# Side tasks of an attention unit moved from between its two chunks to behind the second

### Which function is being tuned?

```python
qkv = x @ w_qkv                                  # x: (16, 512, 128)
attn = softmax(q @ k^T / sqrt(8))                # per batch and head, 512 x 512
x = layernorm(x + (attn @ v) @ w_out)
# per expert: first 320 of the tokens that chose it; the rest take the fallback
x = layernorm(x + moe(x))
```

### What was edited?

All side tasks stand behind the unit's second chunk, ahead of the value product, in the program of TensorE and ScalarE and in the order of the ring. On VectorE a norm task's reciprocal comes after the unit's fourth maximum instead of the second, and the normalisation after the first maximum of the next unit instead of the third of its own.

```diff
--- before.py
+++ after.py
@@ -147,8 +147,7 @@
     for u in range(UNITS):
         n = GROUP * u
         task = [("misc", u)] if u in TASK else []
-        late = TASK.get(u, "").startswith("max")
-        RING += [("exp", n), ("exp", n + 1)] + ([] if late else task) + [("exp", n + 2), ("exp", n + 3)] + (task if late else [])
+        RING += [("exp", n), ("exp", n + 1), ("exp", n + 2), ("exp", n + 3)] + task
     assert len(RING) % RING_BANKS == 0
     exp_place = {i: p for p, (kind, i) in enumerate(RING) if kind == "exp"}
     task_place = {i: p for p, (kind, i) in enumerate(RING) if kind == "misc"}
@@ -500,10 +499,8 @@
                 task = TASK.get(u)
                 task = task if task is not None and has(task, b) else ""
                 chunk(b, c, u, 0, ahead)
-                if task and not task.startswith("max"):
-                    side_task(b, c, u, task)
                 chunk(b, c, u, 1, ahead)
-                if task.startswith("max"):
+                if task:
                     side_task(b, c, u, task)
                 if u > 0:
                     pv(b, c, u - 1)
@@ -618,10 +615,8 @@
                 task = TASK.get(u)
                 task = task if task is not None and has(task, b) else ""
                 exps(b, u, (0, 1))
-                if task and not task.startswith("max"):
-                    side_copy(b, c, u, task)
                 exps(b, u, (2, 3))
-                if task.startswith("max"):
+                if task:
                     side_copy(b, c, u, task)
                 if u % ST == 0 and u > 0:
                     e_raw(b, u // ST - 1, tasks_before(b, RAW_AFTER[u // ST - 1]))
@@ -725,13 +720,13 @@
                 for t in range(ST):
                     if ahead is not None:
                         maximum(ahead[0], ahead[2], u % 2 * 2 + t // 2, t % 2)
-                    if task.startswith("norm"):
-                        if t == 1:
-                            invert(count, task_bank(u))
-                        elif t == 2 and task == "norm3":
-                            normalise(b - 1, 1 - c, 3, task_bank(u))
-                        elif t == 2:
-                            normalise(b, c, int(task[-1]), task_bank(u))
+                    if task.startswith("norm") and t == ST - 1:
+                        invert(count, task_bank(u))
+                    if before.startswith("norm") and t == 0:
+                        if before == "norm3":
+                            normalise(b - 1, 1 - c, 3, task_bank(u - 1))
+                        else:
+                            normalise(b, c, int(before[-1]), task_bank(u - 1))
                     if before.startswith("max") and t < 2:
                         mb, half = (b + 1, 0) if before == "max0" else (b, 1)
                         if t == 0:
```

### What does the profiler show before the change?

The page is one execution under the profiler, slowest core; times in us unless marked ns, Lnnn a source line. Parts: engine busy times, 40 slices in busy tenths (PEclk is TensorE's granted clock), DMA queues, the critical chain, the costliest instruction groups (busy, mean ns, idle before and its releaser), DMA issues. The chain is left out here.

```text
span 1076.9 us, 19194 instructions
## 1 busy us (share of the span) xinstructions
PE 999.5 (93%) x7032; PEld 387.3 (36%) x7032; DVE 850.3 (79%) x1860; ACT 736.3 (68%) x1406; POOL 307.8 (29%) x310
## 2 busy tenths in 40 slices
PE   4799999999999999999999999999999877599994
PEld 1123333332333233233333233333322445477773
DVE  3798888989898988989898989889894679612176
ACT  2057878787887878787778878787878653043446
POOL 4102132130303031230303031321001003776588
PEclk9999999999999999999999999999999999789997
DMA  3824354526244343536253443535100454222255
GB/s 129 224 60 144 56 147 96 143 75 134 97 102 133 67 136 75 154 77 153 89 110 115 84 135 66 146 91 136 16 12 2 127 176 166 70 42 28 22 157 156
DMA packets 103213, 111.76 MB, mean 104 GB/s; under 512 B 14160, under 2 KB 88144, under 8 KB 103120
## 3 DMA queue, kind: packets, MB, share of 16 engines
q1 hardware_dynamic: 98128, 103.64, 36.3%
q0 software_dynamic: 4992, 6.90, 3.5%
HBM read 57.61 MB, written 52.10 MB: 102 GB/s over the span
## 5 line engine op out<-in xcount | busy, mean ns | idle before, releaser
L646 DVE TENSOR_REDUCE neg_max<-max_ps 128x1 f32<-128x512 f32 x1024 | 657.0, 679 | 102.4 <-PE max_ps L405 99.6
L531 ACT ACTIVATE probs<-ring_ps 128x512 f32<-128x512 f32 x1024 | 545.9, 601 | 140.6 <-PE ring_ps L423 140.4
L405 PE MATMUL max_ps<-k_main,q_main 64*128 64x512 bf16 x1024 | 387.9, 393 | 12.4 <-DMA k_tail<-qk_rows 6.0
L423 PE MATMUL ring_ps<-q_tail,k_tail 64*128 64x512 bf16 x1024 | 316.3, 379 | 1.0 <-DMA q_tail<-max_part 0.9
L413 PE MATMUL ring_ps<-q_main,k_main 64*128 64x512 bf16 x1024 | 312.1, 382 | 1.5 <-ACT probs L531 0.6
L434 PE MATMUL pv_ps<-probs,v_ones 128*32 128x512 f32 x2048 | 272.8, 605 | 0.8 <-ACT probs L531 0.8
L413 PEld LDWEIGHTS ring_ps<-q_main,k_main 64*128 64x128 bf16 x1024 | 67.5, 94 | 273.9 <-ACT probs L531 231.0
L405 PEld LDWEIGHTS max_ps<-k_main,q_main 64*128 64x128 bf16 x1024 | 95.9, 94 | 123.6 <-DVE neg_max L646 70.5
L291 POOL CAST part<-whole 128x512 bf16<-128x512 f32 x28 | 17.0, 606 | 370.2 <-ACT whole L547 370.2
L423 PEld LDWEIGHTS ring_ps<-q_tail,k_tail 64*128 64x128 bf16 x1024 | 95.4, 95 | 11.6 <-DMA q_tail<-max_part 2.1
L303 POOL TENSOR_TENSOR rstd<-moments,attn_minus_half 128x4 f32<-128x4 f32 x15 | 15.5, 1033 | 208.3 <-DVE moments L698 208.3
(11 more groups left out here) (176 smaller groups left out, 900.9 us busy)
## 6 DMA issues: line engine op xcount, KB each, us to landing
qk_rows<-part SPq DMA_DIRECT2D x96, 384.0 KB, 3.3
q_main<-qk_rows SPq DMA_DIRECT2D x64, 256.0 KB
k_main<-qk_rows SPq DMA_DIRECT2D x64, 256.0 KB
x_rows<-z SPq DMA_DIRECT2D x16, 272.0 KB, 3.3
x_stage<-in_L_attn_x POOLq DMA_DIRECT2D x16, 256.0 KB, 3.5
z<-in_L_attn_x SPq DMA_DIRECT2D x16, 256.0 KB, 5.6
sum_rows<-z SPq DMA_DIRECT2D x16, 256.0 KB, 4.3
z<-sum_rows SPq DMA_DIRECT2D x16, 256.0 KB, 5.1
```

What stands on the lines that cost most here:

```text
L405: nc.tensor.matmul(max_ps[:, n % BANKS, :], q_main[c][rows, pair, t * P:(t + 1) * P], k_main[c][rows, pair, :], start=True, stop=True).the ...
L423: nc.tensor.matmul(exp_bank(n), k_tail[c][rows_of(j % 2), 2 * g + j // 2, t * P:(t + 1) * P], q_tail[c][rows_of(j % 2), 2 * g + j // 2, :] ...
L531: nc.scalar.activation(probs[u % 2][:, j, :], exp_bank(n), ACT.Exp, scale=SCALE).then_inc(exp_done, 1)
L646: nc.vector.tensor_reduce(neg_max[pair // HP][:, parity_of(slot), pair % HP, t:t + 1], max_ps[:, n % BANKS, :], AX.X, ALU.max, negate=True ...
```

### How fast was the old version?

| | before |
|---|---|
| median of 3 runs | 1078.39 us (1078.21 to 1079.88) |
| the profiled execution | 1078.82 us |
| its span in the trace | 1076.9 us |
| TensorE matmul busy | 999.5 us, 93% |
| VectorE busy | 850.3 us, 79% |
| ScalarE busy | 736.3 us, 68% |
| GpSimd busy | 307.8 us, 29% |
| from 40 to 840 us (attention): PE, DVE, ACT busy | 790.33, 703.02, 623.56 us |

### What happened to the run time?

Slower: a run takes 2.4% more time than it did.

The changed kernel takes 1104.45 us (median of 4 runs, 1104.13 to 1104.67) against 1078.30 us for the kernel before (1077.30 to 1079.88): a ratio of 1.0241, 95% interval 1.0223 to 1.0259, so 26.15 us slower. The span of the profiled execution grew from 1076.9 to 1102.7 us.

A forecast was written before the change was run, and what follows sets the result against it. It took attention to be bound by TensorE, almost without a gap, with VectorE close behind limiting it through the maxima's three banks. 63 norm tasks x 0.42 = 26 us, taken as 21 after give-backs: 1099 us, 1084 to 1110 in 8 of 10.

The forecast's parts named there:

- the hold: Norm tasks' ring bank, freed after the next unit's first maximum: fourth exponent tile stops TensorE, 63 x 0.42 = 26 us.
- the give-back: Taken off the 26 us, leaving 21: VectorE holding TensorE anyway before units without a task, and the joined chunks.
- Joining the two chunks: Score products of attention units: ending the split saves at most a few hundredths of a microsecond per task.
- The stop, 0.42 us after each of four norm tasks: TensorE stands still 0.45 to 0.5 us at the next unit's fourth exponent tile; about 0.42 reach the chunk's end.
- a microsecond or two: Total that the joined chunks return over the attention stage, counted as a gain against the 26 us.
- Its way to the other side: Normalisation holds no ring; about 145 moved tasks each save 0.1 us: about 1064 us; faster by over 0.2%: chance 0.10.

### Why was the prediction nearly right, and where it was not?

The measured outcome is 26.15 us slower, 1078.30 to 1104.45 us. The main cause is that VectorE gives back the ring bank of a norm task one maximum too late. The side task's bank is claimed four places later. With the task behind the fourth exponent tile, that is the fourth tile of the next unit, and the changed VectorE order does one more maximum (0.645 us) before it normalises and releases. TensorE issues in order and stands still at that tile, which goes 1.38 us into its unit instead of 0.88. With the normalisation put straight behind the reciprocal, and every task left where the change put it, the kernel took 1086.43 us: 18.0 us of the 26.15 are this hold. (The two kernels ran in different sessions. Counted from the kernel before in each session, 1078.30 and 1079.74 us, it is 19.5 us; the spans of the two traces differ by 17.8.) With the hold made one maximum longer it took 1140.17 us, in one run. The direction, the main cause and its place were as predicted. The two terms of the sum, the hold and the give-back, were both off, in opposite ways.

**Joining the two chunks gives nothing.** The prediction read this from a unit without a task, where the last score product is held by the three banks of the maxima until 1.18 us. This was right for most units: those that hold xT, k and proj kept their length to 0.01 us.

**The stop, 0.42 us after each of four norm tasks, was too large a term.** Measured: the units after norm3, norm0 and norm2 took 0.41 us more each, the unit after norm1 0.22 us. In that last one TensorE was already waiting for VectorE, which computes statistics in the same stretch (the unit took 3.23 us before against 2.74 for the other unit that transposes maxima), and with the hold shortened it still takes 3.41 us. Of its 0.22 us the hold is 0.04, and the unit behind it is 0.12 us shorter with the hold than without (2.50 us against 2.62), so after norm1 the hold costs nothing in the end. Over 63 norm tasks the 18.0 us are 0.29 us each; the prediction's 0.42 made 26.

**The give-back, the step that failed.** The prediction took 5 us off its 26 us: some because VectorE would have held TensorE anyway where a unit without a task follows, "a microsecond or two" for the joined chunks. The first is wrong for the unit it had in mind, as the unit without a task after norm2 took the full 0.41 us; what was absorbed was absorbed after norm1. The second has the wrong sign. With the norm tasks' hold shortened, a batch still took 49.56 us against 48.93, and over the 13 full batches that is 8.1 us. Three units hold it: the one with q takes 3.77 us for 3.56, the one with norm2 3.39 for 3.09, the one after norm1 3.41 for 3.23.

In the first two VectorE has just split the maxima into parts, and the joined chunks find the banks of the maxima taken: the third and the fourth score product wait, 0.26 and 0.49 us with q, 0.27 and 0.57 us with norm2, where before neither waited more than 0.12 us. In the one after norm1, which has no task between its chunks in either kernel, the last score product goes 0.19 us later, behind a VectorE that also computes statistics. Over the whole kernel the weight loads of the score products waited for VectorE's maxima 149 times before (70.5 us in total) and 319 times with the hold shortened (143.4 us). The runs place it: the unit with q is back at 3.56 us when q is left between the chunks, the units after norm1 and with norm2 at 3.23 and 3.09 us when the norm tasks are. That the pause of the split had let VectorE catch up is read from these waits; no run changed VectorE's work in these units.

**What was left out.** Two further terms, seen in the traces. First, the ring keeps a place for a side task that a batch does not have (in the first and the last two batches, ten places in all). With that place in the middle, the fourth exponent tile waits for the first of its own unit: before, the unit of the absent proj of the first batch took 2.88 us, in the changed kernel 2.50. In its timeline before:

```profile
84.56 0.09 PEld L413 LDWEIGHTS ring_ps<-q_main,k_main 64*128 64x128 bf16 x1 [0.84 <-ACT probs L531]
...
85.91 0.09 PEld L413 LDWEIGHTS ring_ps<-q_main,k_main 64*128 64x128 bf16 x1 [0.59 <-ACT probs L531]
```

The places are not worth the same everywhere: behind the absent outT of the first batch the next unit gave the 0.38 us back (3.18 us for 2.80), and in the last batch the unit of the absent k went from 2.88 to 1.97 us. With only the six tasks moved that ScalarE reads, the three batches took 0.2, 1.0 and 2.1 us less than before, 3.2 us together. That outweighs the 0.16 us more in each full batch, and the kernel took 1078.84 us against 1079.74, a difference within the noise.

Second, the stretch behind attention became about 2 us longer: from the copy of outT to the end it takes 235.3 us of span against 233.5. In the ten microseconds there the granted clock is 1.00 before and 0.68 after; these are windows over the end of attention in the two kernels (PE, PEld, DVE, ACT, POOL busy, PEclk, DMA share, GB/s), before and after:

```profile
840.00:850.00 10.00, 6.27 (x48) 4.08 (x44) 3.68 (x16) 4.24 (x8) 1.25 (x3) 1.00 0.10 23
```

```profile
864.00:874.00 10.00, 6.88 (x37) 5.13 (x30) 3.80 (x17) 2.93 (x5) 0.77 (x3) 0.68 0.08 21
```

The last projection, the first transposes behind it and the router's first logits in the two timelines, before and after:

```profile
844.05 1.16 PE L391 MATMUL ring_ps<-w_out,outT 128*128 128x128 f32 x8 [0.67 <-ACT outT L567]
...
846.18 0.66 PE L1042 MATMUL tr_ps<-ident,z 128*128 128x128 f32 x4 [0.98 <-DVEq L1277]
...
849.56 1.07 PE L1049 MATMUL logit_ps<-x1T,w_r 128*32 128x512 f32 x8
```

```profile
868.01 2.08 PE L390 MATMUL ring_ps<-w_out,outT 128*128 128x128 f32 x8 [0.67 <-ACT outT L564]
...
871.07 1.11 PE L1037 MATMUL tr_ps<-ident,z 128*128 128x128 f32 x4 [0.98 <-DVEq L1272]
...
875.40 1.07 PE L1044 MATMUL logit_ps<-x1T,w_r 128*32 128x512 f32 x8
```

The same eight matmuls take 2.08 us for 1.16, as at the lower of the two levels, 1.2 GHz for 2.4. Counted from the start of the projection, the changed kernel is 0.93 us behind at the transposes and 1.88 us behind at the logits, whose matmuls are as long as before again (1.07 us). So the delay arises in the stretch with the lower clock, and it is about the 1.8 us that are left at the end. TensorE had the same idle gaps ahead of the projection in both (0.80, 0.68 and 0.67 us). The kernel with the shortened hold shows 0.70 and 2.07 us too, the one that left the norm tasks in the middle 1.00 and 1.16. In the four traces with late norm tasks these matmuls take 1.65 to 2.08 us, in the two without 1.16. There is one trace of each kernel: whether the clock falls there because of the late norm tasks, and why, was not tried and stays open.

So the sum, from the three traces (before, hold shortened, changed). From hold shortened to changed it is 17.8 us, the hold. From before to hold shortened it is 8.1 us in the 13 full batches, the joined chunks; the three other batches take 2.8 less, and the stretch behind attention 1.9 more. The remaining 0.8 us lie ahead of the first value product, whose start differs by 0.9 us even between the changed kernel and the one with the longer hold, which are alike up to there; they are not put down to the change. That makes the 25.8 us of span. The predicted 20.7 us held 22 to 23 us for the hold (26 less the part of the give-back for VectorE), some 5 too many, and booked as a gain of 1 to 2 us what cost 8. That these errors partly cancel is luck, and so is the closeness of its 26 us before the give-back to the measured 26.15. Its way to the other side counted about 145 moved tasks; there are 150, which at 0.1 us each would have given 1063 us instead of 1064.

The Trainium skill, Perfetto Trace Analysis, section Optimization Strategy, says that the same gap repeating for a stretch on the engine that should be saturated can mean that SBUF or PSUM is short for the next tile. The trace agrees, with one addition: 62 waits on the same releaser, 43.2 us in total, shrank to 14 and 2.8 us by giving a bank back a maximum (0.645 us) sooner and not by more banks.

### What carries over to other kernels?

When a producer moves in a ring of buffers, find who claims its slot next, and compare the time when that is wanted with the end of everything the reader now does first; one instruction of 0.645 us ahead of the release cost about 18 us over 63 uses. Look at order on the reading engine before blaming the place: with the same places and the release earlier, 18.0 of 26.15 us were gone. And a split that looks like a broken pipeline may be the pause in which a nearly saturated neighbour catches up, so take what joining gives from the units where that neighbour has extra work too, not from the quiet one alone.

### What did the runs show that was not expected?

- A ring place reserved for a task that a batch does not have can cost time by where it stands: a unit of the first batch took 2.88 us with the empty place between its chunks, where its fourth exponent tile needs the bank of its first, and 2.50 with it at the end.
- Behind the changed attention stage the granted clock over ten microseconds was 0.68 instead of 1.00, eight matmuls took 2.08 us instead of 1.16, and from the copy of outT to the end of the kernel it took 1.8 us longer. The Trainium skill, Perfetto Trace Analysis, section Matmul Optimizations, says that TensorE's power follows its utilization, so that matmuls should run back to back; these rows agree only in that the clock fell where TensorE had gaps, and the gaps ahead of the projection were the same in both kernels.
